# Attention queries and keys split into high and low parts once, kept in DRAM, and loaded straight into the stacked operands

### What is the reference?

```python
x = x + _L0_attn_ref(_layernorm(x, axis=-1), ...)      # state space, 2048 tokens
x = x + _L0_xattn_ref(_layernorm(x, axis=-1), ctx_2048, ctx_2048)
x = x + _L0_ffn_ref(_layernorm(x, axis=-1), ...)       # four experts

def _L0_xattn_ref(q, k, v):                            # q, k, v: 8 x 256 x 512
    qh = q.reshape(b * h, d // h, m)                   # 64 heads of 32 x 512
    kh = k.reshape(b * h, d // h, -1)
    vh = v.reshape(b * h, c // h, -1)
    qk = jnp.einsum('bdm,bdn->bmn', qh, kh) / sqrt(32)
    sm = jax.nn.softmax(qk, axis=-1)                   # 512 x 512 for each head
    return jnp.einsum('bmn,bcn->bcm', sm, vh).reshape(b, c, m)
```

### What was edited?

`Finish` writes each normalised query tile into a ring of two tiles instead of eight; ScalarE rounds it to its high part, GpSimd subtracts to get the low part, and both are stored to DRAM, tile by tile. A tile is rounded only when the two stores of the tile two before it have landed. In the inputs stage of each half the context rows of that half are loaded, split in the same way, one 128x512 tile per convolution step, and stored. In the attention the raw tiles and all per-step splitting are gone: six loads per step bring the high or low rows straight into the strips of a stack slot, two steps ahead, and the loads of the first four steps are issued at the start, ahead of the stores of `Finish`.

```diff
-        self.xn = sb("xn", [P, HT, E], F32)
+        self.xn = sb("xn", [P, 2, E], F32)
+        self.q_hi = sb("q_hi", [P, 2, E], F32R)
+        self.q_lo = sb("q_lo", [P, 2, E], F32R)
         self.x1_st = sh.sem(n + "x1_stored")
-        self.q_st = sh.sem(n + "q_stored")
+        self.q_st = [sh.sem(f"{n}q_stored{i}") for i in range(2)]
+        self.qhi_ok, self.qlo_ok = sh.sem(n + "q_hi_ready"), sh.sem(n + "q_lo_ready")
...
     def store_queries(self, sp):
-        for i in range(2):
-            sp.wait_ge(self.xn_ok, HT // 2 * (i + 1))
-            t = slice(HT // 2 * i, HT // 2 * (i + 1))
-            sp.dma_start(self.sh.d_qn[self.rows, :].rearrange("(t p) e -> p t e", p=P)[:, t, :],
-                         self.xn[:, t, :]).then_inc(self.q_st, 16)
+        for t in range(HT):
+            sp.wait_ge(self.qlo_ok, t + 1)
+            rows = slice(self.rows.start + t * P, self.rows.start + (t + 1) * P)
+            for part, tile in enumerate((self.q_hi, self.q_lo)):
+                sp.dma_start(self.sh.d_q[part][rows, :], tile[:, t % 2, :].bitcast(F32)).then_inc(
+                    self.q_st[t % 2], 16)
 
     def stored(self, sp):
         sp.wait_ge(self.x1_st, 16)
-        sp.wait_ge(self.q_st, 32)
+        for i in range(2):
+            sp.wait_ge(self.q_st[i], 32 * HT // 2)
+
+    def high(self, act):
+        for t in range(HT):
+            act.wait_ge(self.xn_ok, t + 1)
+            after(act, self.q_st[t % 2], 32 * (t // 2))
+            act.activation(self.q_hi[:, t % 2, :], self.xn[:, t % 2, :], ACT.Copy).then_inc(self.qhi_ok, 1)
+
+    def low(self, pool):
+        for t in range(HT):
+            pool.wait_ge(self.qhi_ok, t + 1)
+            pool.tensor_tensor(self.q_lo[:, t % 2, :], self.xn[:, t % 2, :], self.q_hi[:, t % 2, :].bitcast(F32),
+                               ALU.subtract).then_inc(self.qlo_ok, 1)
...
         dve.wait_ge(self.rstd_ok, 1)
         for t in range(HT):
-            dve.tensor_scalar(self.xn[:, t, :], self.sh.acc[:, t, :], self.mv[:, t, 0:1], self.rstd[:, t:t + 1],
+            after(dve, self.qlo_ok, t - 1)
+            dve.tensor_scalar(self.xn[:, t % 2, :], self.sh.acc[:, t, :], self.mv[:, t, 0:1], self.rstd[:, t:t + 1],
                               ALU.subtract, ALU.mult).then_inc(self.xn_ok, 1)
...
+                def load_key(g, r):
+                    at = placed(sp, (half * HT + g) * P)
+                    after(sp, klo_ok, g - 1)
+                    sp.dma_start(kraw[:, r, :], sh.d_ctx[bass.ds(at, P), :]).then_inc(k_ld[r], 16)
+
+                def store_key(g, r):
+                    at = placed(sp, (half * HT + g) * P)
+                    sp.wait_ge(klo_ok, g + 1)
+                    for part, tile in enumerate((k_hi, k_lo)):
+                        sp.dma_start(sh.d_k[part][bass.ds(at, P), :], tile[:, r, :].bitcast(F32)).then_inc(k_st[r], 16)
...
                 if before:
                     before.store_rows(sp)
-                for g in range(2, 4):
-                    load(g, g % 2)
+                for g in range(2):
+                    load_key(g, g)
+                load(2, 0)
                 if before:
                     before.store_queries(sp)
+                load(3, 1)
+                if before:
                     before.stored(sp)
+                for g in range(2, 4):
+                    store_key(g - 2, g % 2)
+                    load_key(g, g % 2)
...
                         load(2 * pair + r, r)
+                        store_key(2 * pair + r - 2, r)
+                        load_key(2 * pair + r, r)
...
+                def low_key(g, r):
+                    pool.wait_ge(khi_ok, g + 1)
+                    pool.tensor_tensor(k_lo[:, r, :], kraw[:, r, :], k_hi[:, r, :].bitcast(F32),
+                                       ALU.subtract).then_inc(klo_ok, 1)
...
+                if before:
+                    before.low(pool)
                 low(1, 1)
+                low_key(0, 0)
...
+                def high_key(g, r, uses):
+                    act.wait_ge(k_ld[r], 16 * (uses + 1))
+                    after(act, k_st[r], 32 * uses)
+                    act.activation(k_hi[:, r, :], kraw[:, r, :], ACT.Copy).then_inc(khi_ok, 1)
...
+                        if c == 2:
+                            high_key(g, r, keys)
...
+                if before:
+                    before.high(act)
                 body(0, 0, 1, first=True)
...
-        raw = [sb("raw_q", [PK, HH, E], F32), sb("raw_k", [PK, HH, E], F32)]
         stack = [sb("stack_q", [P, NS, HH, E], F32R), sb("stack_k", [P, NS, HH, E], F32R)]
...
+                def stacks(g, s, first=False):
+
+                    at = placed(sp, (NS * g + s) * P)
+                    if not first:
+                        sp.wait_ge(t_ok, NM * (NS * (g - 1) + s + 1))
+                    for w in range(2):
+                        for c in range(PARTS):
+                            rows = src[w][int(c == LOW[w])][bass.ds(at, P), :].rearrange("(h p) e -> p h e", p=XD)
+                            sp.dma_start(stack[w][XD * c:XD * (c + 1), s, :, :].bitcast(F32), rows).then_inc(
+                                stack_ld[w][s], 16)
+
                 def step(g, s, first=False, last=False, tail=False, swap=False):
                     k = NS * g + s
-                    if first and s == 1:
+                    if first and s == 0:
                         before.store_rows(sp)
                         before.store_queries(sp)
-                    if swap and s == 0:
+                    if first and s == NS - 2:
                         before.stored(sp)
-                    if not tail:
-                        at = placed(sp, k * P)
-                        for w in range(2):
-                            if known(first, s, 1):
-                                sp.wait_ge(stack_ok[w], HH * k)
-                            rows = src[w][bass.ds(at, P), :].rearrange("(h p) e -> p h e", p=XD)
-                            for c in range(PARTS):
-                                sp.dma_start(raw[w][XD * c:XD * (c + 1), :, :], rows).then_inc(raw_ld[w], 16)
+                    if s < 2 and not first and not tail:
+                        stacks(g, s + 2)
+                    if s >= 2 and not last and not tail:
+                        stacks(g + 1, s - 2)
                     if known(first, s, 3):
...
+                for s in range(NS):
+                    stacks(0, s, True)
+                walk(sp, step, NS, ROUNDS, 3)
...
                 before.invert(pool)
                 pool.wait_ge(before.rstd_ok, 1)
+                before.low(pool)
...
-                def low(w, k, s):
-
-                    at = slice(XD * LOW[w], XD * (LOW[w] + 1))
-                    for h in range(HH):
-                        pool.wait_ge(hi_ok[w], HH * k + h + 1)
-                        st = stack[w][at, s, h, :]
-                        pool.tensor_tensor(st, raw[w][at, h, :], st.bitcast(F32), ALU.subtract).then_inc(
-                            stack_ok[w], 1)
-
                 def step(g, s, first=False, last=False, tail=False):
-                    k = NS * g + s
-                    if tail:
-                        pool.wait_ge(stack_ok[1], HH * NS * ROUNDS)
-                        scale(g, s, k, first)
-                        return
-
-
-                    if known(first, s, 1):
-                        pool.wait_ge(stack_ok[1], HH * k)
-                    else:
-                        pool.wait_ge(mrow_set, 1)
-                    low(0, k, s)
-                    pool.wait_ge(stack_ok[0], HH * (k + 1))
                     if known(first, s, 3):
-                        scale(g, s, k, first)
-                        pool.wait_ge(o_ok, k - 2)
-                    low(1, k, s)
+                        scale(g, s, NS * g + s, first)
...
-                    if j == 0:
+                    if m == 0:
                         for w in range(2):
-                            pe.wait_ge(stack_ok[w], HH * k + i + 1)
+                            pe.wait_ge(stack_ld[w][s], 16 * PARTS * (g + 1))
...
-                def high(w, h, k, s, first):
-
-                    if h == 0:
-                        act.wait_ge(raw_ld[w], 16 * PARTS * (k + 1))
-                        if known(first, s, NS):
-                            act.wait_ge(t_ok, NM * (k - NS + 1))
-                    act.activation(stack[w][0:PK, s % NS, h, :], raw[w][:, h, :], ACT.Copy).then_inc(hi_ok[w], 1)
...
-                        if m in HIGHS and not tail and not (last and s == NS - 1):
-                            piece = HIGHS.index(m)
-                            high(piece // HH, piece % HH, k + 1, s + 1, first)
...
-                for w in range(2):
-                    for h in range(HH):
-                        high(w, h, 0, 0, True)
+                before.high(act)
...
-        sh.d_qn = nc.dram_tensor("query_rows", (TOK, E), F32, kind="Internal").ap()
```

(46 more changed lines are left out.)

### What does the profiler show before the change?

One profiled execution on the slowest core, in us unless ns is written; L12 is line 12 of the kernel. 1 busy time (PEld: TensorE's weight loads), 2 busy tenths in 40 slices (PEclk: granted clock), 3 DMA queues, 4 the chain that ended last, 5 costly groups with the idle time before them and its releaser, 6 DMA issues. The chain is left out here.

```text
span 2404.1 us, 33857 instructions
## 1 busy us (share of the span) xinstructions
PE 2185.6 (91%) x10864; PEld 1621.1 (67%) x10864; DVE 1589.5 (66%) x2301; ACT 1077.3 (45%) x1957; POOL 1009.8 (42%) x779
## 2 busy tenths in 40 slices
PE   5979999999999996997999999999995788888598
PEld 3867777778778774776777877777773333333477
DVE  5857666676676655875676676666664887785553
ACT  2644344344344332453443443443441677776332
POOL 2513443443443432412543543543533555663433
PEclk9989999999999997998999999999997889899799
DMA  3242110130110103333110111100102634442523
GB/s 109 78 135 67 41 46 18 45 98 18 45 46 18 46 1 98 123 99 121 55 29 27 54 41 66 55 28 27 55 1 79 144 89 118 110 104 54 162 87 105
DMA packets 162232, 164.75 MB, mean 69 GB/s; under 512 B 10016, under 2 KB 116640, under 8 KB 162080
## 3 DMA queue, kind: packets, MB, share of 16 engines
q1 hardware_dynamic: 162144, 163.67, 23.5%
HBM read 132.31 MB, written 31.33 MB: 68 GB/s over the span
## 5 line engine op out<-in xcount | busy, mean ns | idle before, releaser
L1030 DVE SCALAR_TENSOR_TENSOR s_cb<-s_b_hs,convp,s_cb 128x510 f32<-128x510 f32 (+2 forms) x384 | 286.8, 747 | 261.8 <-ACT s_cb L928 244.1
L989 POOL TENSOR_TENSOR s_h_lo<-s_hf,s_h_hi 128x512 fp32r<-128x512 f32 x128 | 165.0, 1289 | 460.2 <-ACT s_h_hi L955 460.2
L974 POOL TENSOR_TENSOR s_w_lo<-s_raw,s_w_hi 128x512 fp32r<-128x512 f32 x128 | 179.8, 1425 | 228.1 <-ACT s_w_hi L908 228.1
L955 ACT ACTIVATE s_h_hi<-s_hf 128x512 fp32r<-128x512 f32 x128 | 80.8, 631 | 428.6 <-DVE s_hf L1079 428.6
L1074 DVE SCALAR_TENSOR_TENSOR s_hf<-s_xs,dskip,s_b_y 128x512 f32<-128x512 f32 x128 | 95.6, 747 | 225.2 <-PE s_b_y L891 225.1
L934 ACT ACTIVATE s_xs<-s_cb 128x512 f32<-128x512 f32 x128 | 80.7, 631 | 321.9 <-DVE s_cb L1030 321.9
L1412 DVE TENSOR_REDUCE x_mx<-x_b_s 128x1 f32<-128x512 f32 x256 | 163.0, 661 | 63.1 <-PE x_b_s L1284 62.7
L248 PE MATMUL s_b_hs<-x_hi,s_w_hi 128*128 128x512 f32 x512 | 152.5, 420 | 20.9 <-POOL s_w_lo L974 20.3
L596 DVE SCALAR_TENSOR_TENSOR b_cb<-b_pin,convp,b_cb 128x510 f32<-128x510 f32 (+2 forms) x192 | 142.9, 745 | 38.4 <-ACT b_cb L538 28.3
L821 PE MATMUL s_b_out<-s_o_hi,s_h_hi 128*128 128x512 f32 x512 | 154.6, 424 | 13.3 <-DVE acc L1018 13.3
L1379 ACT ACTIVATE x_pt<-x_b_t 128x512 f32<-128x512 f32 x256 | 146.1, 601 | 40.0 <-PE x_b_t L1299 38.7
(11 more groups left out here) (187 smaller groups left out, 5241.2 us busy)
## 6 DMA issues: line engine op xcount, KB each, us to landing
s_raw<-in_winT SPq DMA_DIRECT2D x128, 256.0 KB, 3.3
s_raw<-in_woutT SPq DMA_DIRECT2D x64, 256.0 KB, 2.8
cbt_rows<-b_cbt SPq DMA_DIRECT2D x16, 768.0 KB, 3.6
s_cbt<-cbt_rows SPq DMA_DIRECT2D x32, 384.0 KB, 6.3
x_raw_q<-query_rows SPq DMA_DIRECT2D x48, 256.0 KB, 5.1
x_raw_k<-in_ctx SPq DMA_DIRECT2D x48, 256.0 KB, 5.3
b_raw<-in_winT SPq DMA_DIRECT2D x32, 256.0 KB, 4.1
m_raw<-in_gu SPq DMA_DIRECT2D x32, 256.0 KB, 3.1
```

Source lines behind the costliest of these rows:

```text
L955: act.activation(h_hi[:, s2 // HPG, s2 % HPG, :], hf[:, s2 % 2, :], ACT.Copy).then_inc(hhi_ok, 1)
L974: pool.tensor_tensor(w, src, hi.bitcast(F32), ALU.subtract).then_inc(lo_ok, 1)
L989: pool.tensor_tensor(h_lo[:, s2 // HPG, s2 % HPG, :], hf[:, s2 % 2, :], h_hi[:, s2 // HPG, s2 % HPG, :].bitcast(F32), ALU.subtract).then_i ...
L1030: dve.scalar_tensor_tensor(out=o, in0=two(b_hs[s % 2][:, :])[:, :, 0:S - d], scalar=sh.convp[:, bass.ds(j, 1), CTAPS - 1 - d], in1=o, op0= ...
```

### What were the times without the change?

| | before |
|---|---|
| median of 3 runs | 2404.9 us (2404.4 to 2407.58) |
| span of the profiled execution | 2404.1 us |
| TensorE (PE) busy | 2185.6 us, 91% |
| VectorE (DVE) busy | 1589.5 us, 66% |
| ScalarE (ACT) busy | 1077.3 us, 45% |
| GpSimd (POOL) busy | 1009.8 us, 42% |
| DMA traffic | 164.75 MB, mean 69 GB/s |
| between 1850 and 2200 us (attention): PE, DVE, ACT, POOL busy | 283.9, 278.5, 240.2, 197.8 of 350 us |

### What was predicted before the run?

In the attention stage TensorE sets the pace, waiting each step for VectorE's chain on the maxima. Terms: -41 + 29 + 15 = +3 us, so 2408 us, 8 times in 10 between 2386 and 2424.

### Did it help?

Slower: a run takes 2.4% more time than it did.

| | before | after |
|---|---|---|
| median | 2406.22 us (4 runs) | 2466.97 us (4 runs, 2460.54 to 2467.23) |
| ratio, 95% interval | | 1.0244 (1.023 to 1.0259) |
| span of the profiled execution | 2404.1 us | 2465.5 us |

The account below looks back on a forecast made before the run.

Parts of the forecast that it names:

- The end of a step gets shorter: End of each attention step: VectorE's chain on the score maxima shrinks from about 4.1 to 1.0 us without GpSimd's subtraction.
- 14 steps at 2.9 us give back 41 us: Attention steps: the transposes' 2.96 us wait for VectorE's chain goes, saving about 41 us over 14 steps.
- The attention starts late: Attention start: query parts queue behind 24 stack loads and the x1 store; first maximum at 1897, about 29 us lost.
- The ring of two query tiles delays the second half: Start of second half: ring turns of about 6 us stand ahead of the first convolution taps, about 15 us later.
- The key split is free: Input stages: key splitting beside the projections costs nothing, since both engines have room.

### Why was the prediction wrong?

The main cause of the measured outcome is the order of one DMA queue. In each attention step the change issues six stack loads, 1.5 MB that are needed two steps later, and the value tile, which is needed within the step, only behind them. The value loads then land 7.2 us after their issue (median), TensorE waits up to 4.2 us for one, and behind such a wait it ran at about the lower clock for some 5 us. With the stack loads moved behind the output store and the value and x1 loads of their step, and nothing else altered, the values land in 3.1 us and the kernel takes 2408.9 us instead of 2467.0.

Point by point:

- **The end of a step gets shorter: right, with some luck in the size.** The prediction said that VectorE's chain on the maxima takes 4.1 us only because GpSimd subtracts the next keys beside it, and that about 41 us come back. With the values ahead, 15 steps take 283.1 us, where they took 328.0 before: 44.9 us. With GpSimd made busy there by operations that nothing reads, two of VectorE's small operations take 0.9 to 1.0 us instead of 0.2, and 25.6 us are lost. The Trainium skill, "SBUF — State Buffer", section "Who interferes with whom", says that VectorE and GpSimd share one pair of ports, held by one of them for a whole instruction, and names `tensor_scalar`, `cast` and operations with two SBUF inputs among those that can contend; the trace agrees: these took 1.2 us beside a GpSimd operation of about 1.24 us, and 0.2 us without one. The luck: TensorE's 14 waits for the chain in these steps, 38.4 us, are gone, but its other idle time grew by 6.2 us, while its products took 12.7 us less, with a mean granted clock of 0.99 instead of 0.92. The sum had neither of the last two.
- **The step that failed: 14 steps at 2.9 us give back 41 us, with no new wait in the loop.** The sum took the saving as given once the chain was short, and put a wait for a load inside a step at nothing, without a reason. The rule that the prediction used at the start of the attention, that a queue keeps its order, was not applied to each step. Before, SyncE's long wait, for GpSimd's output, stood right in front of the output store and the value load, and the raw loads of the next step left behind them (2007.73 against 2006.56 us). Now its long wait, for TensorE's scores, stands in front of the stack loads, and the value load stands behind these. So its request leaves late (at 2084.90 us in one step, 6.7 us after the output that the store in front of it carries was ready, against 0.8 us with the values ahead), and then the stack loads fill the engines at 247 GB/s. This took 56.3 us (339.4 against 283.1 for the 15 steps), more than the chain gave: 36.6 us more idle time of TensorE, and 19.7 us more for the same products at the lower clock. The Trainium skill, "DMA: Bandwidth & Descriptors", section "Queues, rings and completion order", says that a DMA engine consumes the descriptors of a ring in order; the trace agrees, with 7.2 us to land behind the six loads and 3.1 us ahead of them.
- **The attention starts late: right, a little too large.** Forecast was 29 us, from the 8 MB that stand ahead of the first query stores; between the stage's statistics and the first transposes 24.3 us were lost. With the stores moved ahead of three of the four stacks, the first maximum came 22.5 us after the stage's start instead of 45.7.
- **The ring of two query tiles delays the second half: right, a little too large.** Forecast was 15 us from turns of about 6 us; a turn took 4.8 us, and the taps came 15.3 us later, 3 of them lost earlier. With the key split left out they came 11.75 us later. Up to the attention 16.6 us were lost in that kernel, of which 5 are not explained.
- **The key split is free: wrong, and small.** The reason given was that ScalarE and GpSimd have room. Left out, it saves 0.3%, about 8 us, and the attention begins 2.5 to 8.7 us earlier. Which of its waits makes this was not tried.

Without the value loads' wait the forecast of +3 us would have been near (with it taken away the kernel is at a ratio of 1.0009), and in part by luck, because the errors of the terms offset: 23 us lost ahead of the attention and not 15, about 25 at its start and not 29, 45 us gained in the steps and not 41. The range named no case in which a load inside the loop comes too late.

### What carries over to other kernels?

When a change moves or replaces the wait in front of a load, write down the new order of issue on that queue, and for each load in it when it is needed: a prefetch for a later step must not stand ahead of a load for this one, and a wait that opens late must not stand ahead of a load that could leave early. Here moving the value requests ahead of the stack loads was worth 58 us, more than the whole gain in compute. The same check is due at the start of a stage, where filling all buffers at once delayed first the stores and then, when these were moved, the first values; with both and the first values in the order of need, the same change took 2392.9 us, 0.6% faster than before.

### What did the runs show of the hardware that was not expected?

A wait of 3.40 us of TensorE is paid for longer than it lasts: the granted clock was 0.55 over the 5.24 us behind it, near the lower of its two levels, 1.2 of 2.4 GHz, and 1.00 over a whole step without it. Behind a wait of 2.96 us in the kernel before it was 0.50 over 2.72 us, and behind a wait of 1.43 us, in the kernel whose GpSimd was made busy, it stayed at 1.00 over the whole step. So a wait can cost twice, in idle time and in slower products behind it: between the changed kernel and the one with the values ahead, 36.6 and 19.7 us over 15 steps. And the issue of a DMA can itself be slow when much is queued: one request of the value tile took 7.69 us to issue behind 18 stack loads and a 2 MB store, where the usual one takes 0.43 us.
